# Wider rows for the scratch buffers of a fused decoder block: 3x stacked query/key rows, one-piece loads and stores

## The chip, the cores and the metric

The kernel runs on one core of one Trainium2 chip. Its engines are TensorE (PE, matrix products, with PEld for its weight loads), VectorE (DVE), ScalarE (ACT), GpSimd (POOL) and SyncE (SP), which here issues every DMA. A DMA moves data between on-chip buffers and device memory on up to 16 DMA engines. The metric is the device time of one execution in microseconds (us), lower is better.

## The reference

One decoder block on x of shape 4 x 1024 x 512 in float32:

```
q, k, v = lin(lin(x, wq), vq), lin(lin(x, wk), vk), lin(lin(x, wv), vv)
q, k, v -> 32 heads of width 16;  attn = softmax(q k^T / 4);  o = attn v
x = layernorm(x + lin(o, wo))
# gated stage: causal conv of kernel 2 over x's rows (512 -> 4 x 512 channels), plus ctx and bias
i, o, g, f = sigmoid, sigmoid, tanh, sigmoid of the four parts
c = f * z0c + i * g;  h = o * tanh(c);  x = layernorm(x + concat(h, c))
# quantised linear: round(x / scale) clipped to +-127, times scale, times ternary weights, plus bias
x = layernorm(x + ffn(x))
```

## The kernel before

A float32 product is made here of three products of rounded parts (hi x hi, hi x lo, lo x hi; float32r operands), summed in PSUM. Where the inner dimension is only 16 (the scores q k^T), the three products are stacked instead: an operand of 48 rows holds (q_hi, q_hi, q_lo) against (k_hi, k_lo, k_hi), so that one matmul makes all three.

Stages, in order, with a barrier of all engines between them:

- `combine` multiplies the weight pairs (wq with vq, and so on) and splits the results.
- `project` (the projection) goes over 8 blocks of 512 columns of x^T. A block has 12 groups of 12 matmuls: 8 groups for q and k, 4 for v. For each q/k group ACT writes the hi part (L230) and DVE the lo part (L243) into one of four buffers `qk_parts`, and SP stores both to the scratch `qk_parts_dram` (L186). ACT waits (`stored`, L229) until a buffer's previous stores have landed. After the 8 groups of a block SP issues the load of the block after the next (`x_block`, 1 MB).
- `attend` (the attention) goes over 64 slots, each a head for two batches. The scores are made twice: the first time (L376) DVE takes row maxima of them (L488), the second time (L394) the maximum is subtracted inside the product by two more rows, and ACT takes the exponential (L468). L403 multiplies with the values. SP loads the operands of slot s + 3 (`load_op`, 12 DMAs on one semaphore), stores the maxima (L313, 8 DMAs a slot), stores the results `out`, and for every two slots loads sums and outputs back (`load_pair`, `load_recips`), which DVE inverts and POOL normalises and splits into `o_parts`; `store_parts` puts them to `attended_parts_dram`.
- `finish` has a turn for each batch: 8 tiles of the output projection (`wo_stage`), 16 convolution groups, 8 quantised tiles, with layer norms whose small row statistics POOL makes. `load_o` brings the attention's output of a batch, as 8 chunks of 128 rows for each of the two parts (`o_hi`, `o_lo`): the first batch's 16 DMAs at the end of the attention's program, later ones 4 at a time in the turn before. Weights are loaded (`conv_w_raw`), rounded by ACT (L978) and split by POOL (L891).

The order of the work on each engine is the order of the code; there is no scheduler. SP issues its DMAs in that order, and an instruction that waits holds all those behind it. The scratch layouts and the loads from them:

```
qk_scr = scr("qk_parts_dram", (2, PARTS, SLOTS * DH, 2 * S), F32)
on_scr = scr("attended_parts_dram", (PARTS, B * KC, 2, P, HALF), F32)
```

## Time and profile before

| | us |
|---|---|
| runs: median (lowest to highest, 3 runs) | 2325.12 (2322.11 to 2325.61) |
| the profiled execution, its own time | 2322.11 |
| its span, first to last instruction | 2320.4 |
| PE, DVE, ACT, POOL busy | 2196.6, 1666.1, 1378.5, 527.1 |
| granted TensorE clock, mean | 0.970 of full speed |

The times of the rows below are those of the profiled execution; the time from the start of the program to the first instruction and after the last lies around the span. The busy time of PE is that of overlapping, pipelined matmuls, so 95% does not mean that it works at its peak. "<-" between two names of an instruction reads "written from"; behind a bar or in brackets it names what ended a wait. "SPq" is SP's queue, on which DMAs are issued. The DMA share is the mean over the 16 DMA engines of the time that they were moving packets; one that is 0.5 can be eight busy engines, or sixteen that are busy half of the time. Buffer numbers are left out of names. A row of the windows view reads: start:end, length, busy us and count of PE, PEld, DVE, ACT and POOL, the granted clock (1.00 is full speed), the DMA share, GB/s.

### The profile page before, as it was taken

The page shows a single profiled execution, that of the slowest core. Times are in us where ns is not written, and L with a number is a line of the kernel's source. Part 1 is how long each engine was busy: PE and PEld are TensorE (multiplying, and loading weights), DVE is VectorE, ACT ScalarE, POOL GpSimd, SP SyncE. Part 2 cuts the span into 40 slices and gives each one's busy share as a digit, 9 for nine tenths or more (in the row PEclk, how much of TensorE's full clock was granted, in tenths as well). Part 3 has the DMA queues.
Part 4 walks back from the last instruction along what each step waited for, and adds up shares of the span by engine and source line. Part 5 has one row for each costly group of instructions (what it writes and reads, how often), then busy time and mean ns, then how long its engine had stood idle before and what let it go on. Part 6 is the DMA issues. An engine that isn't in the chain of part 4 may idle for free. (4 is left out here: it accounts for less than half of the span.)

```text
span 2320.4 us, 41687 instructions
## 1 busy us (share of the span) xinstructions
PE 2196.6 (95%) x11688; PEld 1261.3 (54%) x11688; DVE 1666.1 (72%) x1709; ACT 1378.5 (59%) x2501; POOL 527.1 (23%) x942
## 2 busy tenths in 40 slices
PE   8999987999999999999999999999987989889895
PEld 4788873444444444444444444444436867667673
DVE  3333337888999999999999999999934456756564
ACT  0112112877888888888888888888873434444343
POOL 0000000011111111111111111111116566755654
PEclk9999995999999999999999999999998999999997
DMA  4355536434444454444544544445445534435331
GB/s 150 107 165 154 153 115 77 82 91 97 97 95 102 86 101 97 94 98 91 104 95 92 98 98 91 103 87 101 84 150 171 197 121 168 163 131 181 100 132 46
DMA packets 207248, 264.91 MB, mean 114 GB/s; under 512 B 106448, under 2 KB 106448, under 8 KB 201040
## 3 DMA queue, kind: packets, MB, share of 16 engines
q1 hardware_dynamic: 207184, 264.14, 45.8%
q8 instruction: 30, 0.49, 0.1%
q14 instruction: 34, 0.28, 0.1%
HBM read 185.90 MB, written 76.02 MB: 113 GB/s over the span
## 5 line engine op out<-in xcount | busy, mean ns | idle before, releaser
L488 DVE TENSOR_REDUCE neg_max<-psum 128x1 f32<-128x1024 f32 x1024 | 1204.8, 1219 | 140.8 <-PE psum L376 140.7
L468 ACT ACTIVATE probs<-psum 128x512 f32<-128x512 f32 x2048 | 1065.9, 605 | 312.0 <-PE psum L394 311.5
L394 PE MATMUL psum<-q_op,k_op 50*128 50x512 f32 x2048 | 757.6, 451 | 7.3 <-ACT probs L468 5.2
L394 PEld LDWEIGHTS psum<-q_op,k_op 50*128 50x128 f32 x2048 | 355.0, 192 | 584.6 <-ACT probs L468 574.6
L376 PE MATMUL psum<-k_op,q_op 48*128 48x512 f32 x2048 | 630.8, 488 | 21.8 <-DMA k_op<-qk_parts_dram 14.3
L403 PE MATMUL psum<-probs,v_op 128*32 128x512 f32 x4096 | 547.3, 606 | 1.6
L376 PEld LDWEIGHTS psum<-k_op,q_op 48*128 48x128 f32 x2048 | 388.9, 315 | 51.1 <-DVE neg_max L488 19.1
L535 POOL CAST neg_max_parts<-neg_max 128x8 fp32r<-128x8 f32 x128 | 24.2, 189 | 911.6 <-DVE neg_max L488 911.6
L149 PE MATMUL psum<-x_hi,conv_w_hi 128*128 128x512 f32 x512 | 211.3, 413 | 11.6 <-DVE x_lo L1165 11.6
L149 PE MATMUL psum<-x_lo,conv_w_hi 128*128 128x512 f32 x512 | 205.8, 402 | 0.0
L149 PE MATMUL psum<-x_hi,conv_w_lo 128*128 128x512 f32 x512 | 205.6, 402 | 0.0
L891 POOL TENSOR_TENSOR conv_w_lo<-conv_w_raw,conv_w_hi 128x1024 fp32r<-128x1024 f32 x64 | 153.3, 2398 | 83.8 <-ACT conv_w_hi L978 83.4
L403 PEld LDWEIGHTS psum<-probs,v_op 128*32 128x32 f32 x4096 | 82.5, 108 | 130.5 <-ACT probs L468 69.5
L230 ACT ACTIVATE qk_parts<-psum,qk_bias 128x512 fp32r<-128x512 f32 x64 | 44.0, 688 | 166.1 <-PE psum L149 166.0
L243 DVE SCALAR_TENSOR_TENSOR qk_parts<-psum,qk_bias,qk_parts 128x512 fp32r<-128x512 f32 x64 | 48.0, 750 | 120.0 <-ACT qk_parts L230 120.0
L982 ACT ACTIVATE x<-y,neg_mean_rstd,rstd 128x512 f32<-128x512 f32 x64 | 52.2, 815 | 132.0 <-POOL neg_mean_rstd L886 132.0
L1218 DVE TENSOR_TENSOR gate_in<-psum,gate_in 128x512 f32<-128x512 f32 x64 | 44.2, 691 | 118.5 <-PE psum L149 118.4
L525 POOL COPY v_op<-values 128x256 f32 (+1 forms) x64 | 25.4, 397 | 454.4 <-issue 343.6
L149 PEld LDWEIGHTS psum<-x_hi,conv_w_hi 128*128 128x128 f32 x512 | 99.7, 195 | 39.0 <-issue 10.3
L149 PEld LDWEIGHTS psum<-x_lo,conv_w_hi 128*128 128x128 f32 x512 | 99.5, 194 | 23.1
L149 PEld LDWEIGHTS psum<-x_hi,conv_w_lo 128*128 128x128 f32 x512 | 98.5, 192 | 23.4
L149 PE MATMUL psum<-x_hi,w_hi 128*128 128x512 f32 x256 | 101.9, 398 | 5.0 <-ACTq L224 5.0
(93 smaller groups left out, 1916.6 us busy)
## 6 DMA issues: line engine op xcount, KB each, us to landing
q_op<-qk_parts_dram SPq DMA_DIRECT2D x384, 128.0 KB, 3.7
qk_parts_dram<-qk_parts SPq DMA_DIRECT2D x128, 256.0 KB, 3.1
conv_w_raw<-in_conv_w_dram SPq DMA_DIRECT2D x64, 512.0 KB, 3.3
k_op<-qk_parts_dram SPq DMA_DIRECT2D x384, 64.0 KB, 3.6
attended_dram<-out SPq DMA_DIRECT2D x64, 256.0 KB, 2.1
attended_parts_dram<-o_parts SPq DMA_DIRECT2D x128, 128.0 KB, 2.1
gate_in<-in_ctx_dram SPq DMA_DIRECT2D x64, 256.0 KB, 3.5
x_block<-in_x_t_dram SPq DMA_DIRECT2D x8, 1024.0 KB, 6.4
```

The lines of the kernel that those rows point to most:

```text
L149: mm = nc.tensor.matmul(out, left, right, start=(first and i == 0), stop=(last and i == n - 1))
L230: nc.scalar.activation(parts[j % 4][:, 0, :], bank[j % 6], ACT.Identity, bias=qk_bias[:, j // KC, j % KC:j % KC + 1]).then_inc(qk_hi, 1)
L243: nc.vector.scalar_tensor_tensor(out=parts[j % 4][:, 1, :], in0=bank[j % 6], scalar=qk_bias[:, j // KC, j % KC:j % KC + 1], in1=parts[j % ...
L376: return nc.tensor.matmul(s1_bank[t % 2][:, lane * HALF:(lane + 1) * HALF], qop[i][r, b, t:S:QT], kop[i][r, b, :], start=True, stop=True)
L394: nc.tensor.matmul(s2_bank[cell % RING], kop[i][r, j // 2, n // 2 * P:(n // 2 + 1) * P], qop[i][r, j // 2, j % 2 * HALF:(j % 2 + 1) * HALF ...
L403: mm = nc.tensor.matmul(pv_bank[32 * j:32 * j + 32, :], vop[k % 2][:, j // 2 * QT + kt, :], probs[n % DEEP][:, j, :], start=(n == 0), stop ...
L468: nc.scalar.activation(probs[n % DEEP][:, j, :], s2_bank[cell % RING], ACT.Exp, scale=SCALE).then_inc(exp_done, 1)
L488: nc.vector.tensor_reduce(mx[b][:, t:t + 1], s1_bank[t % 2][:], AX_X, ALU.max, negate=True).then_inc(maxed, 1)
L525: nc.gpsimd.tensor_copy(vop[i][:, :, 0:DH], values_of[:, bass.ds(s, 1), :, :] .rearrange("p s t d -> p (s t) d")).then_inc(v_ready, 1)
L891: G.tensor_tensor(cwl[i % 4][:], raw[i % 2][:], cwh[i % 4][:].bitcast(F32), ALU.subtract).then_inc(w_lo, 1)
L982: A.activation(dst, y[r][:], ACT.Identity, bias=nmr[:, r:r + 1], scale=rstd[:, r:r + 1]).then_inc(normed, 1)
L1218: V.tensor_tensor(gin[g][:], bank[2 + g], gin[g][:], ALU.add).then_inc(gate_in, 1)
```

## The change

The scratch for q and k now has the layout of the stacked operand: for each slot 48 rows, in which the part that occurs twice (q_hi, k_hi) is stored twice. The projection stores three pieces of a group instead of two; the attention loads an operand with one DMA for each lane and each of q and k. The normalised outputs are stored by one DMA for a pair of slots, as (slot, lane, row), and `load_o` gathers its 128 rows as 4 pieces of 32. The counts of the semaphores follow. Nothing that is computed changes.

```diff
@@ -179,17 +179,19 @@
                     for j in range(2 * KC):
                         m = j % KC
                         slot0 = (m // 2 * 2 + beta) * (HEADS // 2) + m % 2 * (P // DH)
+                        rows = qk_scr[j // KC, slot0 * ROWS:(slot0 + P // DH) * ROWS, cols]\
+                            .rearrange("(s r d) n -> s r d n", r=3, d=DH)
 
                         sp.wait_ge(qk_lo, blk * (2 * KC) + j + 9)
-                        for part in range(PARTS):
-                            rows = qk_scr[j // KC, part, slot0 * DH:slot0 * DH + P, cols]
-                            sp.dma_start(rows, parts[j % 4][:, part, :].bitcast(F32)).then_inc(stored[j % 4], DMA)
+                        for r, part in enumerate((0, 0, 1) if j < KC else (0, 1, 0)):
+                            sp.dma_start(rows[:, r, :, :], parts[j % 4][:, part, :].bitcast(F32))\
+                                .then_inc(stored[j % 4], DMA)
                     if blk + 2 < BLK:
 
                         sp.wait_ge(x_made, blk + 1)
                         load_x_block(sp, x, x_t, i, (blk + 2) * HALF)
                 for i in range(4):
-                    sp.wait_ge(stored[i], PARTS * DMA * (BLK * 2) + DMA)
+                    sp.wait_ge(stored[i], 3 * DMA * (BLK * 2) + DMA)
 
             @block.tensor
             def _(pe):
@@ -226,7 +228,7 @@
                     for i in range(2):
                         for j in range(2 * KC):
                             act.wait_ge(proj, (it * 2 + i) * GROUPS + j + 1)
-                            act.wait_ge(stored[j % 4], ((it * 2 + i) * 2 + j // 4) * (PARTS * DMA) + DMA)
+                            act.wait_ge(stored[j % 4], ((it * 2 + i) * 2 + j // 4) * (3 * DMA) + DMA)
                             nc.scalar.activation(parts[j % 4][:, 0, :], bank[j % 6], ACT.Identity,
                                                  bias=qk_bias[:, j // KC, j % KC:j % KC + 1]).then_inc(qk_hi, 1)
 
@@ -293,18 +295,16 @@
         u_stored = norm["u_stored"]
 
         LAST = SLOTS // 4 - 1
-        OPS = 12 * DMA
+        OPS = 4 * DMA
         MAXES = 2 * PARTS * DMA
+
         def load_op(sp, i, s):
-            q, k = [qk_scr[m, :, bass.ds(s * DH, DH), :] for m in range(2)]
-            k = k.rearrange("a r (b l n) -> a r b l n", b=2, l=2)
+            q = qk_scr[0, bass.ds(s * ROWS, ROWS), :].rearrange("r (b n) -> r b n", b=2)
+            k = qk_scr[1, bass.ds(s * ROWS, ROWS), :].rearrange("r (b l n) -> r b l n", b=2, l=2)
             for lane in range(2):
-                r0 = LANE * lane
-                for r, (q_part, k_part) in enumerate(((0, 0), (0, 1), (1, 0))):
-                    rows = slice(r0 + r * DH, r0 + (r + 1) * DH)
-                    sp.dma_start(qop[i][rows, :, :].bitcast(F32), q[q_part].rearrange("r (b n) -> r b n", b=2))\
-                        .then_inc(op_in[i], DMA)
-                    sp.dma_start(kop[i][rows, :, :].bitcast(F32), k[k_part, :, :, lane, :]).then_inc(op_in[i], DMA)
+                rows = slice(LANE * lane, LANE * lane + ROWS)
+                sp.dma_start(qop[i][rows, :, :].bitcast(F32), q).then_inc(op_in[i], DMA)
+                sp.dma_start(kop[i][rows, :, :].bitcast(F32), k[:, :, lane, :]).then_inc(op_in[i], DMA)
 
         def store_max(sp, i, b):
             for lane in range(2):
@@ -338,7 +338,7 @@
                         sp.wait_ge(split, s * 2 + 3)
                         store_max(sp, (k + 1) % 4, 0)
                     if k % 2 == 0 and not first:
-                        store_parts(sp, norm, on_scr, it - 1, k // 2)
+                        store_parts(sp, norm, on_scr, it * 2 + (k - 4) // 2)
                     if not (first and k == 0):
 
                         sp.wait_ge(pv_out, s + 1)
@@ -362,10 +362,10 @@
 
                 sp.wait_ge(v_ready, SLOTS)
                 sp.dma_start(late["x2"][:, 0:KC, :], wo_t.rearrange("(c p) n -> p c n", p=P)).then_inc(late["wo_in"], DMA)
-                sp.wait_ge(norm["parts_stored"], PAIRS // B * PART_STORES + DMA)
+                sp.wait_ge(norm["parts_stored"], (SLOTS // 8 + 1) * DMA)
                 for n in range(2 * KC):
                     load_o(sp, late, on_scr, 0, n)
-                store_parts(sp, norm, on_scr, PAIRS // 2 - 1, 0)
+                store_parts(sp, norm, on_scr, PAIRS - 2)
                 sp.wait_ge(pv_out, SLOTS + 1)
                 store_out(sp, norm, us_scr, SLOTS - 1, 1)
 
@@ -598,19 +598,12 @@
         .then_inc(norm["o_in"], DMA)
 
 
-PART_STORES = 4 * DMA
-
-
-def store_parts(sp, norm, on_scr, two, half):
-
-    sp.wait_ge(norm["lo_made"], two * 2 + half + 2)
+def store_parts(sp, norm, on_scr, t):
+
+    sp.wait_ge(norm["lo_made"], t + 2)
     sp.sem_inc(norm["waited"], 1)
-    for head in range(2):
-        for bl in range(2):
-            p0 = 64 * head + VW * bl
-            row = (half * 2 + head) * VW
-            sp.dma_start(on_scr[:, bass.ds(two, 1), bl, row:row + VW, :].rearrange("a o p n -> p (a o) n"),
-                         norm["parts"][p0:p0 + VW, :, :].bitcast(F32)).then_inc(norm["parts_stored"], DMA)
+    sp.dma_start(on_scr[:, bass.ds(t * P, P), :].rearrange("a p n -> p a n"), norm["parts"][:].bitcast(F32))\
+        .then_inc(norm["parts_stored"], DMA)
 
 
 def recips(dve, nc, norm, t):
@@ -624,7 +617,7 @@
     pool.wait_ge(norm["o_in"], t * (2 * DMA) + 2 * DMA)
     nc.gpsimd.tensor_tensor(norm["o"][:], norm["o"][:], norm["den"][:], ALU.mult).then_inc(norm["o_made"], 1)
     pool.wait_ge(norm["o_made"], t + 1)
-    pool.wait_ge(norm["parts_stored"], t * PART_STORES + DMA)
+    pool.wait_ge(norm["parts_stored"], t * DMA + DMA)
     pool.sem_inc(norm["waited"], 1)
     nc.gpsimd.tensor_copy(norm["parts"][:, 0, :], norm["o"][:]).then_inc(norm["hi_made"], 1)
     pool.wait_ge(norm["hi_made"], t + 1)
@@ -636,7 +629,7 @@
 
     i, c = n // KC, n % KC
     for part, dst in enumerate((late["o_hi"], late["o_lo"])):
-        src = on_scr[part, bass.ds(b * KC + c, 1), i, :, :].rearrange("a p n -> p (a n)")
+        src = on_scr[part].rearrange("(h l q) n -> h l q n", l=2, q=VW)[bass.ds(b * 16 + c * 4, 4), i, :, :]
         sp.dma_start(dst[:, n, :].bitcast(F32), src).then_inc(late["o_in"][i], DMA)
 
 
@@ -806,7 +799,7 @@
                 for t in range(4, TT):
                     sp.wait_ge(row_out, x_free(t))
                     load_x(0, t)
-                store_parts(sp, norm, on_scr, PAIRS // 2 - 1, 1)
+                store_parts(sp, norm, on_scr, PAIRS - 1)
 
                 def store(b, k, place):
                     sp.wait_ge(normed, place + 1 + RING)
@@ -819,7 +812,7 @@
                         if m == 0 and not last:
 
                             sp.wait_ge(row_full, wo_row(b, first) + TT)
-                            sp.wait_ge(norm["parts_stored"], PAIRS * PART_STORES + DMA)
+                            sp.wait_ge(norm["parts_stored"], (PAIRS + 1) * DMA)
                             sp.sem_inc(waited, 1)
                         if not first:
                             for j in range(2):
@@ -1267,10 +1260,10 @@
 
 def build(nc, a, out):
     scr = lambda name, shape, dt: nc.dram_tensor(name, shape, dt, kind="Internal").ap()
-    qk_scr = scr("qk_parts_dram", (2, PARTS, SLOTS * DH, 2 * S), F32)
+    qk_scr = scr("qk_parts_dram", (2, SLOTS * ROWS, 2 * S), F32)
     us_scr = scr("attended_dram", (SLOTS, P, HALF), F32)
     r_scr = scr("recips_dram", (SLOTS * 4, HALF), F32)
-    on_scr = scr("attended_parts_dram", (PARTS, B * KC, 2, P, HALF), F32)
+    on_scr = scr("attended_parts_dram", (PARTS, SLOTS * 2 * VW, HALF), F32)
     with ExitStack() as ctx:
         pair = [ctx.enter_context(nc.psum_tensor(f"psum{i}", [P, 2 * HALF], F32)) for i in range(4)]
         mem = {
```

On SP in the projection, one block after the other, before (`qk_parts` are the four buffers, `qk_parts_dram` the scratch; sizes are those of the written side):

```order
L186 DMA qk_parts_dram<-qk_parts 128x512 x16
L129 DMA x_block<-in_x_t_dram 128x4x512
L186 DMA qk_parts_dram<-qk_parts 128x512 x16
L129 DMA x_block<-in_x_t_dram 128x4x512
L186 DMA qk_parts_dram<-qk_parts 128x512 x32
```

and now:

```order
L187 DMA qk_parts_dram<-qk_parts 8x16x512 x24
L129 DMA x_block<-in_x_t_dram 128x4x512
L187 DMA qk_parts_dram<-qk_parts 8x16x512 x24
L129 DMA x_block<-in_x_t_dram 128x4x512
L187 DMA qk_parts_dram<-qk_parts 8x16x512 x48
```

A block has half as many stores again, the load stays behind the last of them, and the written side has 8 as its first dimension.

On SP in the attention's loop, the start of a slot with an even number, before (operand loads, then maxima, then `o_parts`):

```order
L307 DMA k_op<-qk_parts_dram 16x2x512
L305 DMA q_op<-qk_parts_dram 16x2048
L307 ISA
L307 DMA k_op<-qk_parts_dram 16x2x512
L338 ISA
L313 DMA q_op<-neg_max_parts 1x128x8 x4
L606 ISA
L612 ISA
L612 DMA attended_parts_dram<-o_parts 32x2x512
L612 ISA
L612 DMA attended_parts_dram<-o_parts 32x2x512
```

and now:

```order
L306 DMA q_op<-qk_parts_dram 48x2048
L307 ISA
L307 DMA k_op<-qk_parts_dram 48x2x512
L338 ISA
L313 DMA q_op<-neg_max_parts 1x128x8 x4
L603 REGISTER_ALU
L605 ISA
L605 DMA attended_parts_dram<-o_parts 128x2x512
```

The maxima follow 4 loads instead of 12, and one store instead of four stands ahead of the next wait; the order of the kinds is the same.

## Rows read from the trace of the kernel before

**Rows 1.** The page's busy time by engine.

```profile
PE 2196.6 (95%) x11688; PEld 1261.3 (54%) x11688; DVE 1666.1 (72%) x1709; ACT 1378.5 (59%) x2501; POOL 527.1 (23%) x942
```

**Rows 2.** Windows of the projection (two) and of the attention.

```profile
98.00:102.00 4.00, 4.00 (x19) 3.23 (x18) 1.25 (x2) 0.00 (x0) 0.00 (x0) 1.00 1.02 231
...
313.00:333.00 20.00, 20.00 (x88) 16.05 (x87) 5.26 (x8) 4.82 (x7) 0.00 (x0) 1.00 0.59 184
...
560.00:1500.00 940.00, 938.92 (x5739) 435.77 (x5735) 849.65 (x740) 761.89 (x1479) 122.43 (x289) 1.00 0.48 96
```

**Rows 3.** Waits: who waited <- for whom: us in total, times, longest.

```profile
PE psum L376 <- DMA k_op<-qk_parts_dram: 14.3, 1, 14.3
...
PE psum L149 <- DMA o_lo<-attended_parts_dram: 3.6, 2, 2.1
POOL x_wo L896 <- DMA x_wo<-in_x_dram: 3.3, 3, 3.0
...
PE psum L394 <- DMA q_op<-neg_max_parts: 1.2, 2, 0.6
...
SPq L334 <- PE psum L394: 141.0, 58, 6.2
```

**Rows 4.** Timeline of ACT in the projection: start, us, instruction.

```profile
314.24 0.69 ACT L230 ACTIVATE qk_parts<-psum,qk_bias 128x512 fp32r<-128x512 f32 x1 [2.02 <-PE psum L149]
317.04 0.69 ACT L230 ACTIVATE qk_parts<-psum,qk_bias 128x512 fp32r<-128x512 f32 x1 [2.11 <-PE psum L149]
```

**Rows 5.** The page's DMA issues: count, KB each, us to landing.

```profile
o_hi<-attended_parts_dram SPq DMA_DIRECT2D x32, 256.0 KB, 4.4
```

**Rows 6.** Windows: stores L186, `o_raw`, `recips`, `o_hi` with `o_lo`.

```profile
333.50:334.00 0.50, 0.50 (x4) 0.41 (x3) 0.16 (x1) 0.00 (x0) 0.00 (x0) 1.00 1.03 389
...
334.50:335.00 0.50, 0.50 (x4) 0.41 (x3) 0.03 (x1) 0.00 (x0) 0.00 (x0) 1.00 1.01 209
...
491.50:493.00 1.50, 1.50 (x12) 0.34 (x9) 1.50 (x2) 1.50 (x4) 0.00 (x0) 1.00 0.54 151
510.50:512.00 1.50, 1.50 (x13) 0.43 (x11) 1.50 (x2) 1.50 (x4) 0.00 (x0) 1.00 0.56 171
1726.00:1736.00 10.00, 7.47 (x45) 2.40 (x45) 3.00 (x2) 5.84 (x12) 0.61 (x6) 1.00 1.06 392
```

**Rows 7.** Timeline of SP's queue, from the projection to the attention.

```profile
79.13 19.03 SPq L186 DMA_DIRECT2D qk_parts_dram<-qk_parts  x16
...
344.54 0.35 SPq L305 DMA_DIRECT2D q_op<-qk_parts_dram  x1
...
351.28 0.56 SPq L307 DMA_DIRECT2D k_op<-qk_parts_dram  x1
```

**Rows 8.** Window of the attention's first loads.

```profile
350.00:355.00 5.00, 0.00 (x0) 0.00 (x0) 0.00 (x0) 0.00 (x0) 0.00 (x0) 0.50 1.03 118
```

**Rows 9.** Timeline of PE, the attention's first matmuls.

```profile
356.52 1.25 PE L376 MATMUL psum<-k_op,q_op 48*128 48x512 f32 x4 [14.31 <-DMA k_op<-qk_parts_dram]
```

**Rows 10.** Timeline of SP's queue, the first of 16 loads by `load_o`.

```profile
1719.24 0.49 SPq L640 DMA_DIRECT2D o_hi<-attended_parts_dram  x1
```

**Rows 11.** The chain that ended last: start, us, what.

```profile
1739.63 7.25 DMA sums<-attended_dram
1748.85 3.44 DMA recips<-recips_dram
...
1776.57 82.59 PE psum L149 x342
```

**Rows 12.** Timeline of SP's queue, the end of a turn.

```profile
2007.21 0.33 SPq L640 DMA_DIRECT2D o_hi<-attended_parts_dram  x1
...
2008.76 0.33 SPq L640 DMA_DIRECT2D o_lo<-attended_parts_dram  x1
...
2010.96 0.33 SPq L773 DMA_DIRECT2D x_wo<-in_x_dram  x1
```

**Rows 13.** Timeline of POOL, the same place.

```profile
2016.29 1.30 POOL L896 TENSOR_TENSOR x_wo<-x_wo,wo_bias 128x512 f32<-128x512 f32 x1
```

## The prediction

> **What bounds the kernel now.** Read the top of the page first [rows 1]: the span is 2320.4 us, the profiled execution took 2322.11 us, and PE is busy 95% of the span. Then the stages [rows 2]. The projection (to 343 us) keeps PE busy throughout, at full clock; the attention (357 to 1733 us) does the same, with DVE at 90% and ACT at 81%; what is missing to 100% lies at the hand-overs and in the last stage. The change touches only DMAs, so the second view is who waits for DMAs [rows 3]: PE 14.3 us once for the first attention operands, 1.2 us in all for the maxima that SP stores, 3.6 us for `o_lo`; POOL 3.3 us for `x_wo`. SP itself waited 141 us for PE before its operand loads: it is early, not late. So DMAs bound nothing today except the two hand-overs between stages; more speed is worth little, while a DMA that gets slower can come onto the path in three places.
>
> **What the instructions become.** In the projection SP issues 24 stores a block instead of 16, and each names its destination as 8x16x512 instead of 128x512. Each attention operand goes from 12 loads to 4, of 48 rows instead of 16. Each pair of slots stores its normalised output with 1 DMA instead of 4. The loads of `o_hi` and `o_lo` stay 32 each of 256 KB [rows 5], but their source now has 4 heads as its outermost dimension (32 rows each), where it was 128 rows.
>
> **How many DMA engines a shape uses.** The kernel already has two transfers with 8 as outermost source dimension: `o_raw` (L586) and `recips` (L597), 256 KB each. While they run the DMA share stands at 0.54 and 0.56, at 151 and 171 GB/s [rows 6]. The 128-row stores of L186 reach a share of 1.03 at 389 GB/s, and the 128-row loads of `o_hi` and `o_lo` hold 1.06 at 392 GB/s for 10 us. So an outermost 8 uses half the engines, and the rate follows the engines. I carry this over: stores 8x16x512 run on 8 engines; a source of 4x32x512 on 4. The last step has no row of its own. The Trainium skill, page "DMA: Bandwidth & Descriptors", section "Why a DMA increments its semaphore by 16 and not by 1", has it as a rule: the number of engines is the largest up to 16 that divides the slowest non-size-1 dimension of both sides. The trace agrees for 8.
>
> **Term 1, the projection: +37 us.** PE makes a group every 2.8 us [rows 4], 12 a block, 8 of them stored. A block is 33.6 us. Today each stored group is 512 KB on 16 engines, hidden: the share is 0.59 while they run [rows 2]. After, it is 768 KB on 8 engines.
> - Fast end: 389 GB/s over 16 is 24.3 GB/s an engine, 194 GB/s for 8; 786 KB take 4.05 us.
> - Slow end: a share of 0.59 over 2.8 us is 26.4 engine-us for 512 KB, so 39.6 for 768 KB, and on 8 engines 4.95 us.
> - I take 4.3 us, nearer the fast end: the second store of a pair drops to 209 GB/s at a share of 1.01 [rows 6], which looks like the memory's side giving way, and 8 engines ask for 194.
> Each value is over 2.8 us, and 8 x 4.3 = 34.4 us plus the `x_block` load between (about 4 us at a share of 1.02, [rows 2]) is 38.4 us, over the block's 33.6. ACT may not overwrite one of the four `qk_parts` buffers before its stores landed, so PE falls behind the stores. The stores start at 79.1 us [rows 7] and then run without a break: 80 + 64 x 4.3 + 6 x 4 = 379 us, 2.5 us more until they land and SP goes on. Attention's loads are issued at about 381.5 instead of 344.5: +37. Bounds: 4.05 us and 2.7 us for a block's load give 358 (+13.5); 4.95 gives 423 (+79).
>
> **Term 2, the first operands: -4 us.** SP issues the first slot's 12 loads in 6.7 us, and PE starts at 356.5, 12 us after the first [rows 7, 9]. From 350 to 355 us all engines are busy (1.03) at only 118 GB/s [rows 8]: 16 rows at a time go slowly. The same 1.18 MB need 10 us at 118 GB/s or 3 us at 392. Gain 0 to 6.5 us; I take 4, as 48 rows lie between 16 and 128.
>
> **Attention itself: 0.** 1376 us of PE, ACT and DVE in turn; the loads are made three slots ahead, and SP's freed issue time (12 issues of about 0.6 us to 4) releases nobody, because of rows 3. The store of `o_parts` in one DMA has half of a pair's 42 us to hide in. If that cover failed, the cost would be the wait of PE L394 for maxima, 1.2 us today.
>
> **Term 3, the hand-over to the last stage: +31 us.** From 1719.2 us SP issues 16 loads of `o_hi`/`o_lo` [rows 10], 4.2 MB. They ran at 392 GB/s to 1737 us. On 4 engines at 24.3 GB/s they take 43 us, so they end near 1767, some 30 us late. What is issued behind them (`x_wo`, `conv_w_raw`, `sums`, `o_raw`) has a part on those 4 engines and waits for its turn. That this happens is already in the trace: `sums`, 16 KB, needed 7.25 us behind them, and it heads the chain that ended last [rows 11]: `sums`, then `recips`, POOL's normalisation, its weight splits, `x_wo`, and the convolution at 1776.6. All of that moves by the backlog; I take 31. PE's own wo tiles start late too (first half of the loads about 1746 instead of 1735), but inside this time. Bounds: +27 with a little hidden; with 151 GB/s at 0.54 (17.5 GB/s an engine) the loads take 60 us: +45 or more.
>
> **Term 4, the three later turns: +20 us.** The last four loads of a turn (1.05 MB) are issued at 2007.2 to 2009.1, just before the wo tiles that need them; SP's `x_wo` load follows at 2010.96 [rows 12]. On 4 engines they occupy 10.8 us and land near 2021 to 2022, with `x_wo` behind. POOL adds the bias to that tile at 2016.29 [rows 13], in order, and its row statistics behind it are what the next convolution waits for: 6.5 us, three times. The other load pairs of a turn delay weights by up to 8 us, which the four weight buffers cover; if not, some us a turn. Bounds: +12, and at 17.5 GB/s (15 us) +31.
>
> **Sum.** 37 - 4 + 31 + 20 = +84 us on the execution's own 2322.1: 2406. The runs' median is 2325.12, so 2408.
>
> **The clock** is a cover that could go: after PE's pause the granted clock is 0.50 at 350 to 355 us [rows 8], the lower of its two levels, 1.2 GHz. If PE's new pauses lowered it in the projection, a group would take 5.6 us and PE, not the stores, would bound. With 2.8 us of work in every 4.3 I expect only short drops, hidden by the stores.
>
> **The rivals.**
> - All engines stay in use, because the buffer side still has 128 partitions. For it: nothing in the trace, where `o_raw` also has 128 partitions on its other side; against it: the share near 0.5. Then 768 KB need 39.6/16 = 2.5 us in 2.8, hidden, the o loads stay at 392 GB/s, and term 2 alone remains: 2322 - 4, so 2318 to 2322, not slower. It decides where the share in the projection exceeds 0.6. 8%.
> - Few engines, and each slower too, as the 8-engine loads at 151 GB/s already show: 4.95 us a group (+79), +45, +31, and -2 for the start: 2475. For it: 118 GB/s at a share of 1.03 proves that engines slow each other at some place. 27%.
> - Few engines at their full rate, the stores nearly hidden: +13.5 + 27 + 15 - 5 = +50: 2373. For it: rows 6's peak; against it: the 209 GB/s of second stores. 25%.
> - The forecast: 40%.
>
> **How the numbers follow.** A change under 0.2% (4.6 us) can't be told from none. The three slower cases hold 92%; the first rival splits into 5% faster and 3% same. The range of 8 in 10 reaches from below the third rival to just over the second: 2352 to 2490.
>
> **What would show it.** In the profile after: DMA share near 0.5 in the projection without a break, and ACT L230 waiting for `qk_parts_dram`; attention's first L376 near 390; steps of attention unchanged; `sums` landing near 1815 by a share of about 0.25 before it; POOL waiting for `x_wo` some 6 us a turn. A share of 0.85 in the projection would refute the step from 8 rows to 8 engines; a projection as long as before with the o loads at 0.25 would leave 2373 or less.

## The result, and the profile after

| | before | after |
|---|---|---|
| median of the runs in one job (lowest to highest), us | 2325.36 (2322.11 to 2326.64) | 2474.07 (2470.52 to 2480.23) |
| the profiled execution, its own time | 2322.11 | 2477.05 |
| PE, DVE, ACT, POOL busy | 2196.6, 1666.1, 1378.5, 527.1 | 2235.3, 1676.5, 1378.2, 524.2 |

The ratio is 1.0645, 95% interval 1.0618 to 1.0671: 149 us slower, where 84 had been forecast. The busy times of DVE, ACT and POOL hardly move. That of PE grows by 38.7 us, with a mean granted clock of 0.940 instead of 0.970; the other 116 us by which the span grows are time in which PE does nothing. PE's longer busy time lies where it also waits more: 16 us of it before the attention, 11 at the attention's end and 12 in the last stage. So most of the loss is waiting, and how much the lower clock costs by itself no run separates. Four lines of the trace tell in which stage. They are from the views of L376, L403, the `gate` tiles and `out_dram`: count, shortest/median/longest ns, first and last start. Of the kernel after:

```profile
L376 PE MATMUL psum<-k_op,q_op x2048: 387/438/818, 409.8 to 1749.6; 48*128 48x512 f32 x187
L403 PE MATMUL psum<-probs,v_op x4096: 589/593/1062, 441.4 to 1793.1; 128*32 128x512 f32 x196
L1016 ACT ACTIVATE gate<-gate_in,conv_bias x64: 705/717/727, 1866.1 to 2438.6; 128x512 f32<-128x512 f32 x64
L807 SPq DMA_DIRECT2D out_dram<-y_out x32: 332/344/784, 2014.1 to 2472.8; - x32
```

and of the kernel before, the first matmul of whose attention stands in [rows 9]:

```profile
L403 PE MATMUL psum<-probs,v_op x4096: 589/593/1062, 388.1 to 1732.9; 128*32 128x512 f32 x196
L1023 ACT ACTIVATE gate<-gate_in,conv_bias x64: 705/722/727, 1784.9 to 2283.7; 128x512 f32<-128x512 f32 x64
L814 SPq DMA_DIRECT2D out_dram<-y_out x32: 332/350/452, 1902.5 to 2317.9; - x32
```

The differences cut the loss in three. The attention starts at 409.8 instead of 356.5: +53.3. From there to the first gate of the convolution it is 1456.3 instead of 1428.4: +27.9. From the first gate to the last output store it is 606.7 instead of 533.0: +73.7. The sum is 154.9, the difference of the two executions.

**Windows of the kernel after**, to be read beside [rows 2] and [rows 8]:

```profile
98.00:102.00 4.00, 4.00 (x19) 3.22 (x18) 1.15 (x2) 0.69 (x1) 0.00 (x0) 1.00 0.53 204
...
204.00:206.00 2.00, 2.00 (x10) 1.63 (x9) 2.00 (x2) 0.00 (x0) 0.00 (x0) 1.00 0.00 0
206.00:300.00 94.00, 84.19 (x339) 66.80 (x338) 26.74 (x33) 13.67 (x19) 0.00 (x0) 0.93 0.48 173
405.00:410.00 5.00, 0.22 (x2) 0.25 (x3) 0.00 (x0) 0.00 (x0) 0.00 (x0) 0.50 1.05 166
1770.00:1780.00 10.00, 9.48 (x33) 2.17 (x32) 3.52 (x2) 5.00 (x10) 3.15 (x3) 0.50 0.53 175
1776.00:1804.00 28.00, 16.67 (x60) 4.33 (x56) 3.52 (x2) 8.89 (x17) 0.00 (x0) 0.56 0.26 102
```

The DMA share is 0.53 at 204 GB/s while the 8x16x512 stores run, and 0.26 at 102 GB/s while the 4x32x512 loads run. No view names the single engine; read as 8 engines and 4, each moves 25.5 GB/s in both cases. But the share is 0.00 at 204 to 206 us: the projection's DMAs have breaks.

**Waits of the kernel after**, beside [rows 3]:

```profile
ACT qk_parts L232 <- DMA qk_parts_dram<-qk_parts: 111.1, 27, 10.8
ACT conv_w_hi L971 <- DMA conv_w_raw<-in_conv_w_dram: 91.2, 13, 31.9
PE psum L149 <- DMA o_lo<-attended_parts_dram: 48.2, 3, 23.1
DVE x_hi L136 <- DMA x_block<-in_x_t_dram: 47.1, 6, 10.5
POOL x_wo L889 <- DMA x_wo<-in_x_dram: 31.3, 8, 7.5
PE psum L149 <- PEq L316: 17.1, 1, 17.1
```

Three of these lines have no term in the forecast's sum: DVE waits 47 us for `x_block`, ACT waits for the convolution's weights, and PE itself waits 48.2 us for `o_lo`, where it waited 3.6 us before [rows 3].

### The profile page after: what moved, and what is told of

It reads as the page before. It is cut to its first block, busy times and chain, and to the rows that moved or that the text cites. A ratio compares the mean times of both kernels' runs of the same rounds, so it can differ in the third digit from the quotient of the medians.

```text
span 2475.3 us, 40345 instructions
## 1 busy us (share of the span) xinstructions
PE 2235.3 (90%) x11688; PEld 1280.1 (52%) x11688; DVE 1676.5 (68%) x1709; ACT 1378.2 (56%) x2501; POOL 524.2 (21%) x942
## 4 chain that ended last, share of the span: by engine, by line
PE 58%; issue 8%; POOL 7%; DMA 4%; DVE 3%; SPq 2%; ACT 1%; POOLq 0%; DVEq 0%; ACTq 0%
PE psum L394 23%; PE psum L403 20%; PE psum L376 10%; PE psum L149 4%; POOL conv_w_lo L884 3%; DMA conv_w_raw<-in_conv_w_dram 2%; SPq L633 2%; POOL rstd L877 1%; DVE neg_max L488 1%; POOL x L894 1%; DMA x_wo<-in_x_dram 1%; PE psum L1077 1%; POOL x_wo L889 1%; DMA attended_dram<-out 1%; POOL var_eps L874 1%
## 5 line engine op out<-in xcount | busy, mean ns | idle before, releaser
L376 PE MATMUL psum<-k_op,q_op 48*128 48x512 f32 x2048 | 629.5, 487 | 24.1 <-DMA k_op<-qk_parts_dram 16.6
L403 PE MATMUL psum<-probs,v_op 128*32 128x512 f32 x4096 | 552.7, 612 | 1.5
L376 PEld LDWEIGHTS psum<-k_op,q_op 48*128 48x128 f32 x2048 | 388.4, 315 | 53.4 <-DVE neg_max L488 19.1
L403 PEld LDWEIGHTS psum<-probs,v_op 128*32 128x32 f32 x4096 | 83.0, 108 | 131.7 <-ACT probs L468 70.9
L971 ACT CAST conv_w_hi<-conv_w_raw 128x1024 fp32r<-128x1024 f32 x64 | 66.5, 1039 | 91.2 <-DMA conv_w_raw<-in_conv_w_dram 91.2
L149 PE MATMUL psum<-wo_hi,o_hi 128*128 128x512 f32 x128 | 53.5, 418 | 65.8 <-DMA o_lo<-attended_parts_dram 48.2
L149 PEld LDWEIGHTS psum<-x_lo,conv_w_hi 128*128 128x128 f32 x512 | 100.4, 196 | 23.1
```

The source lines that it names most:

```text
L149: mm = nc.tensor.matmul(out, left, right, start=(first and i == 0), stop=(last and i == n - 1))
L376: return nc.tensor.matmul(s1_bank[t % 2][:, lane * HALF:(lane + 1) * HALF], qop[i][r, b, t:S:QT], kop[i][r, b, :], start=True, stop=True)
L403: mm = nc.tensor.matmul(pv_bank[32 * j:32 * j + 32, :], vop[k % 2][:, j // 2 * QT + kt, :], probs[n % DEEP][:, j, :], start=(n == 0), stop ...
L971: A.copy(cwh[i % 4][:], raw[i % 2][:]).then_inc(w_hi, 1)
```

## The experiments

In the table every kernel has its median and its ratio from a job in which the kernel before ran too. The kernel before had 2325.36 us beside after, 2322.01 beside the next four kernels, 2325.49 beside "half the o loads later" and "all three orders", and 2327.93 beside the rest. The ratio is not the quotient of the two medians, and differences to after are between jobs, so they are good to a few us only: by the ratios 52, 45, 76 and 52 us less than after read 46, 43, 83 and 57. The three stretches come from the same rows as above, of one profiled execution each. Stages whose code is the same in several kernels differ there by up to 5, 8 and 7 us (first, second and third stretch); smaller differences say nothing.

| kernel | median, us | ratio to before (95%) | attention starts | to first gate | to last store |
|---|---|---|---|---|---|
| before | | 1 | 356.5 | 1428.4 | 533.0 |
| after | 2474.07 | 1.0645 | 409.8 | 1456.3 | 606.7 |
| q/k part alone | 2367.71 | 1.0210 (1.0192 to 1.0228) | 410.3 | 1425.5 | 526.2 |
| output part alone | 2426.85 | 1.0456 (1.0439 to 1.0473) | 360.8 | 1460.3 | 602.4 |
| after, rows interleaved | 2422.41 | 1.0447 (1.0426 to 1.0468) | 354.5 | 1456.5 | 604.0 |
| after, x block first | 2429.31 | 1.0462 (1.0439 to 1.0484) | 363.9 | 1460.4 | 606.0 |
| after, four small o loads for one | 2397.68 | 1.0289 (1.0241 to 1.0338) | 412.4 | 1445.5 | 535.3 |
| after, o loads spread | 2422.13 | 1.0402 (1.0355 to 1.0449) | 412.4 | 1464.3 | 543.0 |
| after, half the o loads later | 2481.33 | 1.0673 (1.0633 to 1.0712) | 409.7 | 1458.3 | 603.8 |
| after, all three orders | 2370.47 | 1.0194 (1.0157 to 1.0232) | 361.3 | 1462.2 | 542.6 |
| all on 16 engines | 2322.43 | 0.9977 (0.9950 to 1.0004) | 355.9 | 1434.6 | 526.4 |
| the same, two orders changed | 2325.18 | 0.9998 (0.9974 to 1.0022) | 356.4 | 1429.8 | 525.8 |

**1 and 2. One part of the change at a time.** The first kernel takes the q/k scratch, its stores and its loads from after and the rest from before; the second the reverse.

```diff
-        src = on_scr[part].rearrange("(h l q) n -> h l q n", l=2, q=VW)[bass.ds(b * 16 + c * 4, 4), i, :, :]
+        src = on_scr[part, bass.ds(b * KC + c, 1), i, :, :].rearrange("a p n -> p (a n)")
```

(against after, with `store_parts` and the scratch as before), and for the second

```diff
-    qk_scr = scr("qk_parts_dram", (2, SLOTS * ROWS, 2 * S), F32)
+    qk_scr = scr("qk_parts_dram", (2, PARTS, SLOTS * DH, 2 * S), F32)
```

(with the stores and `load_op` as before).

> The changed kernel with the scratch of the normalised outputs, its stores and the loads of o_hi and o_lo put back to the form before. In the changed kernel the attention's first loads were issued 55.6 us later than before and the last stage lost the rest of the 155 us. Theory (the two parts are separate, each through its own transfers on fewer DMA engines): the projection stays as in the changed kernel, loads issued at about 400 us, and everything behind it runs as before, 2322 + 53 = 2375 us (2370 to 2385), with DMA share 1.06 while the o loads run. Rival (the longer projection or the wider operand loads disturb the later stages too, for example by the clock): over 2400.

> The kernel before with only the scratch of the normalised outputs, its one-piece store and the loads of o_hi and o_lo changed. Theory: projection and attention as before, first matmul of the attention at 356.5 us; the hand-over loses about 20 us and the turns about 75, 2322 + 95 = 2417 us (2405 to 2430), and this gain or loss adds up with that of the other half to the whole 150. Rival (what was lost in the turns comes from the clock after the slower projection or from the wider operand loads): under 2380.

Measured: +46 and +105 us over before, together 151 against 149 for the whole. The first lies 2 us below its expected band, the second inside. The parts add up, and the table puts them apart: the q/k part costs only at the start, the output part behind the attention (its start 4.3 us later is no more than equal code differs). The output part is the larger; its terms had been put at 51 us together.

**3. Engines or bytes?** The rows of a slot lie interleaved (row 3d + r), so that a store's destination is again 128 rows with a stride; the same three stores and the same 50% more bytes.

```diff
-                            .rearrange("(s r d) n -> s r d n", r=3, d=DH)
+                            .rearrange("(p r) n -> p r n", r=3)
...
-                            sp.dma_start(rows[:, r, :, :], parts[j % 4][:, part, :].bitcast(F32))\
+                            sp.dma_start(rows[:, r, :], parts[j % 4][:, part, :].bitcast(F32))\
```

> The changed kernel, but with the 48 rows of a slot interleaved (row = 3 x d + r instead of 16 x r + d), so that a store's written side is 128 rows at a step of 3 and not 8 pieces of 16. The bytes and the number of stores are the same as in the changed kernel. Theory (the projection was slow because a written side of 8 pieces uses 8 engines): DMA share above 0.8 in the projection, its end back at 343 us, and the total 53 to 60 us below the changed kernel, near 2418. Rival A (it was the bytes, 1.5 times as many written to device memory): at most 10 us gained. Rival B (both: on 16 engines the memory takes 262 GB/s, so 768 KB need 2.9 us in a group of 2.8): the same as the theory within 3 us, since a block's stores still fit in its 33.6 us.

Measured: 52 us less than after, just short of the expected 53 to 60, and the attention starts at 354.5, 2 us before that of the kernel before. The window of this kernel in the projection:

```profile
206.00:300.00 94.00, 94.00 (x405) 75.55 (x404) 34.42 (x39) 19.09 (x26) 0.00 (x0) 1.00 0.59 216
```

PE is busy all 94 us, at 216 GB/s. The expected share above 0.8 did not come: the window also holds the v groups, which store nothing. The kernel before has 0.52 at 151 GB/s in the same window, so the strided stores need no more engine time for a byte than the dense ones. The extra bytes cost nothing that shows; without the fall to 8 engines there is no loss in this stage.

**4. The order of SP's queue.** After with the next x block's load issued ahead of a block's 24 stores.

```diff
+                    if blk + 2 < BLK:
+                        sp.wait_ge(x_made, blk + 1)
+                        load_x_block(sp, x, x_t, i, (blk + 2) * HALF)
                     for j in range(2 * KC):
...
-                    if blk + 2 < BLK:
-
-                        sp.wait_ge(x_made, blk + 1)
-                        load_x_block(sp, x, x_t, i, (blk + 2) * HALF)
```

> The changed kernel with one thing moved: the load of x_block for the block after the next is issued ahead of a block's stores instead of behind them. In the changed kernel the DMA engines stand idle for some 6 us of a block of 41.5 us, since DVE waits up to 10.5 us for that load before it can write the next lo parts. Theory (that wait is the part of the projection that the forecast lacked): the stores run without a break, a block takes 8 x 3.86 + 4 = 35 us instead of 41.5, over 6 blocks 30 to 40 us less, so 2435 to 2445 in all and the attention's loads issued at 360 to 370 us. Rival (the stores' own rate bounds the block): less than 8 us gained.

Measured: 45 us less, 6 us better than the expected band, still with the 8x16x512 stores. Its window and its wait:

```profile
206.00:300.00 94.00, 94.00 (x403) 75.28 (x402) 35.46 (x41) 17.87 (x25) 0.00 (x0) 1.00 0.55 207
```

```profile
ACT qk_parts L232 <- DMA qk_parts_dram<-qk_parts: 69.1, 23, 3.3
```

ACT still waits for stores, 3.3 us at most, and PE does not notice. So most of the 53 us of the kernel after was a loop through three engines, to be seen in its timelines. SP's queue, then DVE:

```profile
183.90 9.95 SPq L187 DMA_DIRECT2D qk_parts_dram<-qk_parts  x8
193.89 1.18 SPq L129 DMA_DIRECT2D x_block<-in_x_t_dram  x1
206.57 6.36 SPq L187 DMA_DIRECT2D qk_parts_dram<-qk_parts  x6
```

```profile
202.33 1.23 DVE L136 CAST x_hi<-x_block 128x2048 fp32r<-128x2048 f32 x1 [6.83 <-DMA x_block<-in_x_t_dram]
203.59 2.29 DVE L138 TENSOR_TENSOR x_lo<-x_block,x_hi 128x2048 fp32r<-128x2048 f32 x1
205.80 2.72 DVE L245 SCALAR_TENSOR_TENSOR qk_parts<-psum,qk_bias,qk_parts 128x512 fp32r<-128x512 f32 x4
```

The load of the x block is behind the late stores. DVE works in order and waits for it before it makes the lo parts of the next block; without lo parts SP has nothing to store from 193.89 to 206.57. A backlog of the stores is thus followed by a break in them, once a block.

**5. The o loads on all engines, layout unchanged.** After, with four DMAs of 32 rows for each one of 4x32 rows.

```diff
-        src = on_scr[part].rearrange("(h l q) n -> h l q n", l=2, q=VW)[bass.ds(b * 16 + c * 4, 4), i, :, :]
-        sp.dma_start(dst[:, n, :].bitcast(F32), src).then_inc(late["o_in"][i], DMA)
+        for h in range(4):
+            src = on_scr[part, bass.ds((b * 16 + c * 4 + h) * (2 * VW) + i * VW, VW), :]
+            sp.dma_start(dst[h * VW:(h + 1) * VW, n, :].bitcast(F32), src).then_inc(late["o_in"][i], DMA)
```

(the count of `o_in` that PE waits for follows).

> The kernel after, with its layouts kept, but each chunk of o_hi or o_lo loaded by four DMAs of 32 rows in place of one with 4 heads as its outermost dimension; the same bytes from the same places. Theory of the engine count: 32 rows again use all 16 engines, so the loads move at a share near 1, SP's issues are no longer held for 2.4 us each, the hand-over and the turns fall back to what the kernel with the q/k part alone shows: 2367 to 2385 us. Rival, that the gathered layout or the pieces themselves are slow: 64 issues instead of 16 and smaller pieces give little or nothing back, 2440 to 2480.

Measured: 2397.68 us, 76 less than after but over the expected band. The turns are back to within 2 us of the kernel before (535.3; the q/k part alone has 526.2), which clears the gathered layout; the hand-over is not (1445.5, still 17 over before). Its timeline of SP's queue and its windows:

```profile
1774.63 3.13 SPq L634 DMA_DIRECT2D o_hi<-attended_parts_dram  x4
...
1804.04 1.81 SPq L634 DMA_DIRECT2D o_lo<-attended_parts_dram  x4
```

```profile
1785.00:1790.00 5.00, 3.40 (x24) 0.79 (x20) 0.26 (x1) 2.79 (x6) 0.00 (x0) 1.00 0.48 140
1790.00:1795.00 5.00, 0.00 (x0) 0.00 (x0) 0.00 (x0) 0.00 (x0) 0.00 (x0) 0.86 0.48 144
1795.00:1800.00 5.00, 0.00 (x0) 0.00 (x0) 0.00 (x0) 0.00 (x0) 0.00 (x0) 0.50 0.45 134
```

Every DMA lands 1.9 us after its issue (median of 32 `o_hi` in this stretch), and the engines are half idle: the share is near 0.48, and up to 0.70 in pieces of 0.2 us, which is more than 8 engines. Yet PE does nothing from 1790 to 1800: 64 issues of mostly 0.45 us keep SP from the barrier until 1806. The Trainium skill, page "DMA: Bandwidth & Descriptors", section "Issuing engines are not separate DMA queues", calls the sequencer's time to start a DMA usually small relative to the DMA itself. At this place it is not: 31 us of issuing in a row for 4.2 MB, which took some 18 us in the kernel before ([rows 10] to the end at 1737).

**6. The o loads spread over a turn.** After, with two of them at the first and two at the third convolution group of a set, in place of four at the third.

```diff
-                            if g == 2 and not last:
-                                for n in (2 * m, 2 * m + 1):
-                                    load_o(sp, late, on_scr, b + 1, n)
+                            if g % 2 == 0 and not last:
+                                load_o(sp, late, on_scr, b + 1, 2 * m + g // 2)
```

> The kernel after, with the loads of the next batch's o_hi and o_lo spread: one chunk (two DMAs of 256 KB) at the first and one at the third convolution group of a set of four, in place of two chunks at the third. The same bytes on the same 4 engines. Theory that the turns lose because weight loads stand behind four o loads (10 us) at once, which the four weight buffers can't cover: each weight load then waits at most some 5 us, which they can, and 20 to 40 us come back of the 75: 2435 to 2455. Rival, that it is the sum of the work on these 4 engines or SP's held issues: no change, within 5 us of 2474.

Measured: 52 us less, more than expected. The turns give back 63.7 us (543.0 instead of 606.7); this execution had come to its first gate 10.6 us later, with an attention of 1390.4 us that the edit does not touch. The same bytes go over the same 4 engines, so their total work is not what bound the turns; four in a row is. The DMA waits between 1880 and 2320 us, of the kernel after:

```profile
ACT conv_w_hi L971 <- DMA conv_w_raw<-in_conv_w_dram: 51.3, 9, 10.0
PE psum L149 <- DMA o_lo<-attended_parts_dram: 48.2, 3, 23.1
POOL x_wo L889 <- DMA x_wo<-in_x_dram: 28.4, 6, 7.5
```

and of this kernel:

```profile
ACT conv_w_hi L970 <- DMA conv_w_raw<-in_conv_w_dram: 23.2, 10, 4.4
PE psum L149 <- DMA o_lo<-attended_parts_dram: 18.8, 3, 6.6
POOL x_wo L888 <- DMA x_wo<-in_x_dram: 17.0, 8, 3.6
```

The longest wait for weights falls from 10.0 to 4.4 us, and PE's own wait for `o_lo` from 48.2 to 18.8 us in all, since half as many o loads are issued right ahead of the wo tiles. The edit shortens both, so it does not tell them apart. In the kernel after one such case reads, on SP's queue and on ACT:

```profile
1880.37 0.57 SPq L633 DMA_DIRECT2D o_hi<-attended_parts_dram  x1
...
1885.99 0.58 SPq L775 DMA_DIRECT2D conv_w_raw<-in_conv_w_dram  x1
```

```profile
1900.34 1.05 ACT L971 CAST conv_w_hi<-conv_w_raw 128x1024 fp32r<-128x1024 f32 x1 [9.49 <-DMA conv_w_raw<-in_conv_w_dram]
```

The weight load is issued 5.6 us after the first of four o loads and is there 14.3 us later. The Trainium skill, page "DMA: Bandwidth & Descriptors", section "Queues, rings and completion order", says that each DMA engine takes the descriptors of a ring in ring order; the trace agrees, as far as it can without a record by engine: this load took 14.3 us, and the median of all such loads is 3.3 us. A load that is spread over all 16 waits for its part on the 4 that are behind.

**7. The hand-over.** After, with the second half of the first batch's o loads behind the last reciprocals. By then I held that SP's issuing sets the hand-over: in the kernel after, with its loads on 4 engines, SP's issues themselves are held, from 0.6 us to 2.44 us each, and PE waits 17.1 us at the barrier for it (1.6 us in the kernel before).

```profile
1769.56 0.62 SPq L633 DMA_DIRECT2D o_hi<-attended_parts_dram  x1
...
1796.02 2.44 SPq L633 DMA_DIRECT2D o_hi<-attended_parts_dram  x1
...
1803.48 2.44 SPq L633 DMA_DIRECT2D o_lo<-attended_parts_dram  x1
```

```diff
                 sp.wait_ge(norm["parts_stored"], (SLOTS // 8 + 1) * DMA)
-                for n in range(2 * KC):
+                for n in range(KC):
                     load_o(sp, late, on_scr, 0, n)
...
+                for n in range(KC, 2 * KC):
+                    load_o(sp, late, on_scr, 0, n)
```

> The kernel after, with the second half of the first batch's o loads (8 of 16 DMAs) moved from the end of the attention's program to behind the last reciprocals in the last stage. The same loads on the same 4 engines. Theory that SP's held issues keep all engines at the barrier, and sums behind 16 loads: SP is done with 8 loads before PE's last L403, the barrier falls at once, the last sums are issued about 20 us earlier, and 15 to 20 us come back: 2454 to 2460. Rival, that the 43 us which 4.2 MB need on 4 engines set the hand-over wherever they are issued: wo tiles 4 to 7 wait for them instead, 0 to 10 us: 2464 to 2474.

Measured: 2481.33 us, nothing gained where 15 to 20 us were expected. My theory fell at its last step. The barrier did fall at once and the sums did come 22 us earlier (issued at 1799.66 instead of 1821.77); PE only waits elsewhere. Its timelines of SP's queue and of PE:

```profile
1799.66 0.62 SPq L582 DMA_DIRECT2D sums<-attended_dram  x1
...
1808.59 0.55 SPq L633 DMA_DIRECT2D o_hi<-attended_parts_dram  x1
```

```profile
1797.18 0.75 PE L149 MATMUL psum<-wo_hi,o_hi 128*128 128x512 f32 x1 [2.78 <-DMA o_lo<-attended_parts_dram]
...
1836.97 0.79 PE L149 MATMUL psum<-wo_hi,o_hi 128*128 128x512 f32 x1 [27.04 <-DMA o_lo<-attended_parts_dram]
```

With 4 engines the loads' own time binds wherever they stand; with 16 engines and four times the issues (experiment 5) SP's issuing does. To lose nothing it takes 16 engines and few issues together.

**8. All three orders together**, layouts and engine counts of after kept: the diffs of experiments 4, 6 and 7 in one kernel.

> The kernel after with three orders changed and all of its layouts kept: the x block's load ahead of the block's stores, the o loads of a turn spread over it, and half of the first batch's o loads behind the hand-over. The parts alone gave 45 and 52 us back, the third is open (0 to 20). Theory that they lie at three places and add up: 2474 - 97 - (0 to 20) = 2357 to 2377, what is left over the kernel before then being the projection's stores on 8 engines (some 10 us) and the hand-over. Rival, that they overlap because the same queue is behind all: 2395 or more.

Measured: 2370.47, in the band: 104 us of the 149 are a matter of order (52 + 45 = 97 by the single experiments, and nothing by the third alone). What stays over before is the hand-over (+34), the turns (+10) and the start (+5).

**9 and 10. Everything on 16 engines.** The interleaved rows of experiment 3 with the one-piece operand loads, and the output scratch as before; then the same with the x block's load first, and the last `sums` and `o_raw` ahead of the other loads of the last stage.

```diff
+                load_pair(sp, norm, us_scr, PAIRS - 1)
...
-                load_pair(sp, norm, us_scr, PAIRS - 1)
```

(that is the second kernel's second order, in the last stage; the other edits stand in the experiments above).

> Stacked rows stored interleaved (row 3d + r of a slot, so a store's destination is again 128 rows), one-piece operand loads, and the output scratch with its stores and loads as in the kernel before. Everything on 16 engines. Theory that the engine count is the whole loss: the projection is as before even with three stores a group, and the start of the attention gives the 2 us of wider operand loads: 2318 to 2325. Rival, that 50 per cent more bytes stored or rows that lie 3 apart cost something by themselves: 2330 to 2350.

> The kernel of interleaved rows and the old output scratch, and two orders changed: the load of the x block ahead of the block's stores, and the last sums and outputs loaded first in the last stage, ahead of the 4 loads of x behind them. If the chain from sums to the first convolution still ends last at the hand-over, a few us come back: 2312 to 2322, 2 to 8 below the kernel before. Rival: wo tiles or weights end last there once sums are early, so no difference to the version without these orders, within 2 us.

Measured, in 12 runs of each beside 23 of the kernel before, which spread from 2310.87 to 2336.05: ratios of 0.9977 and 0.9998. Neither can be told from the kernel before. The first lies in its expected band; the second, at 2325.18, misses its 2312 to 2322, and its rival fits. The projection with three stores a group is back at PE's pace, by this row of the first of them:

```profile
206.00:300.00 94.00, 94.00 (x405) 75.55 (x404) 34.65 (x40) 19.09 (x26) 0.00 (x0) 1.00 0.58 212
```

and its attention starts 0.6 us earlier. Sums first brought nothing that shows. It should shorten the stretch to the first gate, which has 1429.8 instead of 1434.6 us, but that lies in the attention (1373.4 instead of 1381.2); from the last group of the attention to the first gate it is 56.4 instead of 53.4. So nothing was found that beats both kernels.

## Why the prediction was right and where it missed

- **Direction and engine counts: confirmed.** 8 engines for an outermost 8 and 4 for an outermost 4, at 25.5 GB/s each; [rows 6] gave 24.3. The step without a row of its own (4 of 4) held: share 0.26. The rival in which all engines stay in use is out, by the share of 0.53 and by experiment 3.
- **Term 1, the projection: 55.6 us instead of 37.** The attention's loads are issued at 400.16 instead of 344.54. The price of a group was too high: 786 KB at 204 GB/s are 3.9 us, below the fast end of 4.05. The step that failed is "run without a break". Between the first stores of two blocks (165.04 and 206.57 us on SP's queue) lie 41.5 us, where I had 38.4: 8 x 3.9 = 31 us of stores, and 10.5 us in which the x block is loaded, split by DVE and the first lo part made. I had 4 us for that. Six such blocks are 250.6 us (80.22 to 330.77) against 230.4, which is the whole miss; the last two blocks came out 2 us shorter than forecast. I had named the queue (the load stands behind the stores) and not asked who waits for the load. With that one order changed the attention's loads are issued at 354.21, 9.7 us later than before, less even than the third rival's +13.5; I had priced that rival by the stores' rate alone.
- **Term 2, the start: 2.3 us instead of 4**, inside its bounds. PE starts 9.6 us after the first load's issue instead of 12.0, and between 9.1 and 10.0 in all ten kernels with the wide loads against 11.7 and 12.0 in the two without; 48 rows go at 166 GB/s where 16 went at 118 [rows 8].
- **Term 3, the hand-over: 27.9 instead of 31**, in its bounds, with a mechanism that was only partly mine. (27.9 is the stretch from the attention's start. The attention itself took 6.9 us more of it and the rest 21.0; in the kernels with the same o loads and a normal attention the rest took 28 to 31, so the two hide each other.) The 43 us of the loads were right (102 GB/s for 4.2 MB is 41). `sums` landed at 1828.3, not near 1815: 81.4 us later than before, of which 53.3 come from the start. But it was not behind the loads on the DMA engines alone: SP did not even issue it, because its own issues were held. The chain of waits of the kernel after, beside [rows 11]:

```profile
1803.48 2.44 SPq L633
...
1806.98 14.72 DMA attended_dram<-out
1821.77 6.49 DMA sums<-attended_dram
...
1830.24 3.43 DMA recips<-recips_dram
```

  The store of the last `out` takes 14.7 us behind the backlog, and `sums` must wait for it.
- **Term 4, the turns: 73.7 instead of 20.** This is the largest miss: a turn became some 21 us longer, where 6.5 had been priced. The part that I priced is there: POOL waits up to 7.5 us for `x_wo` where I had 6.5. Two steps failed. One is the sentence that four weight buffers cover a delay of up to 8 us. They do not: in the first turn the chain that ended last goes through three weight loads, each 13 to 14 us from issue to landing:

```profile
1885.99 14.32 DMA conv_w_raw<-in_conv_w_dram
...
1917.38 12.86 DMA conv_w_raw<-in_conv_w_dram
...
1947.25 13.96 DMA conv_w_raw<-in_conv_w_dram
```

  The other is a term that I put at nothing. I wrote that the last o loads come just before the wo tiles that need them, and priced only what stands behind them; PE itself waits for `o_lo` there, once a turn, 23.1, 12.7 and 12.4 us. Experiment 6 shows that the runs of four o loads are the cause: halving them takes 64 of the 74 us away. How the loss divides between weights, `o_lo` and `x_wo` stays open, since that edit shortens all three and the chain names no weight load in the later two turns.
- **The attention: as expected within what one execution shows.** It took 1383.3 us from its first to its last group instead of 1376.4, with a clock of 0.50 in its last 25 us (window 1770 to 1780 above). The kernel on 16 engines has a dip to 0.59 at that place too, with its loads at full rate:

```profile
1720.00:1730.00 10.00, 9.03 (x36) 2.46 (x28) 3.52 (x2) 5.56 (x11) 3.15 (x3) 0.59 1.02 375
```

  and the q/k part alone took 1373.8. The output part alone and all three orders together, on the other hand, have the o loads on 4 engines and no dip (1377.5 and 1377.6 us). So I do not put it down to the slow DMAs; where it comes, the o loads run meanwhile and the hand-over hides it.
- **The clock in the projection** fell to a mean of 0.93 (206 to 300 us, with PE busy for 84 of the 94) and cost nothing that could be separated.
- **The second rival** (2475) has the measured total and not its reasons: it had each engine slower, at 17.5 GB/s, and the engines ran at 25.5. Had I trusted the total, I would have looked for contention that is not there. The range up to 2490 holds the measured 2474 only because of this rival, so that it held is in part luck; the sum itself (84 on the runs' median gives 2409, not 2408) was 65 us too low. In the profiled executions term 1 was 19 us too small and term 4 was 54.
- One thing stays open: the last stretch takes 533.0 us in the kernel before and 526 in all three kernels that have its output scratch. I have one profiled execution of each, and did not test what makes those 7 us.

## What to carry to other kernels

The outermost dimension of a DMA's source or destination decided here how much of the 16 engines it used (a share of 0.26 for 4, 0.53 for 8, 1.06 for 128): ask for the count before the bytes. A transfer that becomes slow is not only paid where it is waited for (here PE's wait for `o_lo`); follow what stands behind it in the queue, and then who, in order, waits for that (here `x_block`, the weights, and SP's way to the barrier). Spreading or reordering gave back 104 of 149 us without touching a byte, but the plain repair was to keep 128 rows outermost.

## What was not expected of the hardware

- An issue on SP's queue is not free of the transfers: with 4 engines behind, an issue takes 2.44 us, as long as the transfer of its 256 KB at 102 GB/s (2.6 us), where the first ones took 0.6 to 0.8. SP is then as late as the DMAs are.
- A DMA of 128 rows, issued behind the backlog on 4 engines, was as late as that backlog: 14.7 us for the 256 KB of the last `out`, against a median of 4.7 in the same kernel and at most 6.2 in the kernel with four small loads. That it waits for its part on those 4 engines is inferred; no view shows one engine.
- A strided destination (rows 3 apart, 2 KB each) ran the projection's stores as well as a dense one: a share of 0.59 at 216 GB/s, against 0.52 at 151 in the same window of the kernel before.
